# Layer passes of a graph and mixer kernel: rows normalised five tiles ahead in a ring of eight, and the next pass's first eight edge tiles fetched at the pass's end

## The edit

The ring of `h` grows from four tiles to eight. The scaling runs five tiles ahead of the product instead of two, the sum of squares six ahead instead of three, and both stand behind the transposed copies and the output of their step instead of before them. The loop of the layer pass covers eight tiles in place of four. At its end GpSimd waits for all stores of `h` and issues the first eight gathers of the following neighbour pass, into `got`, which now lives across the passes, with semaphores of their own; the neighbour passes z1 and z2 then start with the gather of tile 8. Pass z0 is as before.

```diff
--- before.py
+++ after.py
@@ -106,9 +106,10 @@
         eng.dma_start(tile[part, j0:j0 + 2, :], view).then_inc(sem, 16)
 
 
-def store_pair(eng, dram, tile, g, j0, sem):
+def store_pair(eng, dram, tile, g, j0, sem, at=None):
+    at = j0 if at is None else at
     for part, view in rows_of(dram, g, j0, j0 + 2):
-        eng.dma_start(view, tile[part, j0:j0 + 2, :]).then_inc(sem, 16)
+        eng.dma_start(view, tile[part, at:at + 2, :]).then_inc(sem, 16)
 
 
 class Pass:
@@ -646,7 +647,7 @@
     with Pass(nc, f"z{l}") as w:
 
         ahead = Weights(w, [arg["L0_gnn_W_self"][l + 1]], kept=k.w_self) if l < 2 else None
-        got = w.sb("got", [PT, T, D])
+        got = k.got
         split = [w.sb(f"split{i}", [PT, 2, D], F32R) for i in "hl"]
         same = w.sb("same", [PT, 2, PE1], F32R)
         first_run = w.sb("first_run", [P, 2, PE1])
@@ -655,7 +656,9 @@
         z = w.sb("z", [PT, J, D])
         pagg = [w.ps(f"pagg{i}") for i in range(2)]
         pz = [w.ps(f"pz{i}") for i in range(2)]
-        gathered = [w.sem(f"gathered{i}") for i in range(T)]
+        early = k.fetched if l else []
+        w.sems.extend(early)
+        gathered = early + [w.sem(f"gathered{i}") for i in range(len(early), T)]
         split_hi, split_lo, same_done, first_done, sum_full, carry_zero, agg_done, agg_hi, agg_lo, z_full, z_done = (w.sem(n) for n in (
             "split_hi", "split_lo", "same_done", "first_done", "sum_full", "carry_zero", "agg_done", "agg_hi", "agg_lo", "z_full", "z_done"))
         z_out = [w.sem(f"z_out{i}") for i in range(J)]
@@ -692,7 +695,7 @@
                     pool.indirect_dma_start(out=k.ps[l][:, :], in_offset=None, in_=z[:, q, :], compute_op=ALU.add,
                                             out_offset=bass.IndirectOffsetOnAxis(ap=k.rows[:, n:n + 1], axis=0)).then_inc(z_out[q], 16)
 
-            for n in range(AHEAD):
+            for n in range(len(early), AHEAD):
                 gather(n)
             for s in range(-2, T):
                 body(s, s % J)
@@ -787,19 +790,21 @@
 
     G = N // GT
     NT = G * J
-    SUM, NORM = 3, 2
+    SUM, NORM = 6, 5
+    U = 2 * J
+    k.fetched = [nc.alloc_semaphore(f"l{l}_fetched{i}") for i in range(U)]
     with Pass(nc, f"l{l}") as w:
         ahead = Weights(w, [arg["L0_gnn_W_neigh"][l]], kept=k.w_neigh)
         pin = w.sb("pin", [PT, J, D])
         junk = w.sb("junk", [PT, 2, D])
         ss, floor, rnorm = w.sb("ss", [PT, J]), w.sb("floor", [PT, J]), w.sb("rnorm", [PT, J])
-        h = w.sb("h", [PT, J, D])
+        h = w.sb("h", [PT, U, D])
         ht = [w.sb(f"ht{i}", [P, 2, C, PT], F32R) for i in "hl"]
         pout = w.sb("pout", [PT, J, D])
         pt = [w.ps(f"pt{i}") for i in range(2)]
         pp = [w.ps(f"pp{i}") for i in range(2)]
         p_in = [w.sem(f"p_in{i}") for i in range(2)]
-        h_out = [w.sem(f"h_out{i}") for i in range(2)]
+        h_out = [w.sem(f"h_out{i}") for i in range(J)]
         p_out = [w.sem(f"p_out{i}") for i in range(2)]
         ss_done, floor_done, rnorm_done, h_done = (w.sem(n) for n in ("ss_done", "floor_done", "rnorm_done", "h_done"))
         t_full, t_hi, t_lo, p_full, p_done = (w.sem(n) for n in ("t_full", "t_hi", "t_lo", "p_full", "p_done"))
@@ -812,7 +817,7 @@
             return not isinstance(n, int) or 0 <= n < NT
 
         def steps(eng, body):
-            tile_steps(eng, body, -SUM - 4, NT, G)
+            tile_steps(eng, body, -SUM, NT, NT // U, peeled=1, per=U)
 
         @block.sync
         def _(sp):
@@ -826,16 +831,15 @@
                     alone(sp, w.sp_waited)
                     if ok(n + J):
                         load_pair(sp, pin, k.ps[l - 1], group(n, jn) + 1, jn - 1, p_in[jn // 2])
-                    store_pair(sp, k.hs[l], h, group(n, jn), jn - 1, h_out[jn // 2])
+                    store_pair(sp, k.hs[l], h, group(n, jn), jn - 1, h_out[(j + NORM) % U // 2], (j + NORM) % U - 1)
                 if ok(s) and j % 2 == 1:
                     sp.wait_ge(p_done, s + 1)
                     alone(sp, w.sp_waited)
-                    store_pair(sp, k.ps[l], pout, group(s, j), j - 1, p_out[j // 2])
+                    store_pair(sp, k.ps[l], pout, group(s, j % J), j % J - 1, p_out[j % J // 2])
             for i in range(2):
                 load_pair(sp, pin, k.ps[l - 1], 0, 2 * i, p_in[i])
             steps(sp, body)
             for i in range(2):
-                sp.wait_ge(h_out[i], 32 * G)
                 sp.wait_ge(p_out[i], 32 * G)
 
         @block.gpsimd
@@ -850,17 +854,15 @@
                     pool.tensor_tensor(rnorm[:, jn:jn + 1], floor[:, jn:jn + 1], k.minus_half[0:PT, 0:1], ALU.pow).then_inc(rnorm_done, 1)
             steps(pool, body)
 
+            for i in range(J):
+                pool.wait_ge(h_out[i], 32 * (NT // U))
+            for n in range(len(k.fetched)):
+                pool.indirect_dma_start(out=k.got[:, n, :], out_offset=None, in_=k.hs[l][:, :],
+                                        in_offset=bass.IndirectOffsetOnAxis(ap=k.src[:, n:n + 1], axis=0)).then_inc(k.fetched[n], 16)
+
         @block.vector
         def _(dve):
             def body(s, j):
-                n, jn = s + SUM, (j + SUM) % J
-                if ok(n):
-                    dve.wait_ge(p_in[jn // 2], 32 * (group(n, jn) + 1))
-
-                    need(dve, ss_done, n - 1)
-                    need(dve, h_done, n - J + 1)
-                    dve.scalar_tensor_tensor(junk[:, jn % 2, :], pin[:, jn, :], 0.0, pin[:, jn, :], ALU.max, ALU.mult,
-                                             accum_out=ss[:, jn:jn + 1]).then_inc(ss_done, 1)
                 if isinstance(s, int) and 0 <= s - (NT - 2 * J) < C:
                     ahead.split_chunk_lo(dve, s - (NT - 2 * J))
                 m = s + 1
@@ -871,20 +873,21 @@
                                       ht[0][:, r, :, :].rearrange("p c t -> p (c t)").bitcast(F32), ALU.subtract).then_inc(t_lo, 1)
                 if ok(s):
                     dve.wait_ge(p_full, s + 1)
-                    need(dve, p_out[j // 2], 32 * group(s, j))
-                    dve.tensor_tensor(pout[:, j, :], pp[j % 2][0:PT, :], k.bias[0:PT, l, :], ALU.add).then_inc(p_done, 1)
+                    need(dve, p_out[j % J // 2], 32 * group(s, j % J))
+                    dve.tensor_tensor(pout[:, j % J, :], pp[j % 2][0:PT, :], k.bias[0:PT, l, :], ALU.add).then_inc(p_done, 1)
+                n, jn = s + SUM, (j + SUM) % J
+                if ok(n):
+                    dve.wait_ge(p_in[jn // 2], 32 * (group(n, jn) + 1))
+
+                    need(dve, ss_done, n - 1)
+                    need(dve, h_done, n - J + 1)
+                    dve.scalar_tensor_tensor(junk[:, jn % 2, :], pin[:, jn, :], 0.0, pin[:, jn, :], ALU.max, ALU.mult,
+                                             accum_out=ss[:, jn:jn + 1]).then_inc(ss_done, 1)
             steps(dve, body)
 
         @block.scalar
         def _(act):
             def body(s, j):
-                n, jn = s + NORM, (j + NORM) % J
-                if ok(n):
-                    act.wait_ge(rnorm_done, n + 1)
-
-                    need(act, t_full, n - J + 1)
-                    need(act, h_out[jn // 2], 32 * group(n, jn))
-                    act.activation(h[:, jn, :], pin[:, jn, :], ACT.Relu, scale=rnorm[:, jn:jn + 1]).then_inc(h_done, 1)
                 if isinstance(s, int) and 0 <= s - (NT - 2 * J) < C:
                     ahead.split_chunk_hi(act, s - (NT - 2 * J))
                 m = s + 1
@@ -894,6 +897,13 @@
 
                     need(act, p_full, m - 1)
                     act.activation(ht[0][:, r, :, :].rearrange("p c t -> p (c t)"), pt[r][:, 0:GT], ACT.Copy).then_inc(t_hi, 1)
+                n, jn, at = s + NORM, (j + NORM) % J, (j + NORM) % U
+                if ok(n):
+                    act.wait_ge(rnorm_done, n + 1)
+
+                    need(act, t_full, n - U + 1)
+                    need(act, h_out[at // 2], 32 * ((n - at) // U))
+                    act.activation(h[:, at, :], pin[:, jn, :], ACT.Relu, scale=rnorm[:, jn:jn + 1]).then_inc(h_done, 1)
             steps(act, body)
 
         @block.tensor
@@ -901,7 +911,7 @@
             def body(s, j):
                 m = s + 1
                 if ok(m):
-                    r, jm = (j + 1) % 2, (j + 1) % J
+                    r, jm = (j + 1) % 2, (j + 1) % U
                     pe.wait_ge(h_done, m + 1)
                     need(pe, t_lo, m - 1)
                     for c in range(C):
@@ -1531,6 +1541,7 @@
             k.w_neigh, k.w_self = ([held.enter_context(nc.sbuf_tensor(f"{n}_{i}", [P, C, D], F32R)) for i in "hl"]
                                    for n in ("w_neigh", "w_self"))
             build_attention_matrix(nc, k, arg, acc, m_hi, m_lo, N, E)
+            k.got = held.enter_context(nc.sbuf_tensor("got", [PT, T, D], F32))
             for l in range(3):
                 build_neighbours(nc, k, arg, l, N, E)
                 if l < 2:
```

## What the kernel has to compute

```python
def _L0_gnn_ref(x, src, dst, W_self, W_neigh, b):
    deg = jnp.maximum(segment_sum(ones_like(dst), dst, n), 1.0)[:, None]
    h = x
    for l in range(3):
        h_neigh = segment_sum(h[src], dst, n) / deg
        rst = jax.nn.relu(h @ W_self[l] + h_neigh @ W_neigh[l] + b[l])
        nrm = jnp.sqrt(jnp.sum(rst * rst, axis=-1, keepdims=True))
        h = rst / jnp.maximum(nrm, 1e-12)
    return h
xn = _layernorm(x)
x = x + _L0_gnn_ref(xn, ...) + _L0_mix_ref(xn[None], ...)[0]
x = x + _L0_ffn_ref(_layernorm(x)[None], ...)[0]
```

## Where the time went without the edit

| what | value |
|---|---|
| three runs | 2764.35 us median (2761.99 to 2769.81) |
| the profiled execution | 2769.09 us, span 2767.4 us |
| TensorE, VectorE, ScalarE, GpSimd busy | 92%, 62%, 38%, 42% of the span |
| TensorE busy in each 50 us from 1350 to 1550 us (pass l1) and from 1750 to 1950 us (pass l2) | 50.00 us, granted clock 1.00 |
| granted clock 1975 to 1990 us (start of pass z2) | 0.50 |
| granted clock 1990 to 1995 us | 0.86 |
| scaling into `h` (L887), pass l2's last | starts at 1959.0 us |
| GpSimd's gathers of 125 rows (L682) | 1.2 us each, 1.5 us apart |

### One profiled run, no edit

How to read it: one execution, slowest core, us unless ns; L and a number is a source line. 1 busy time by engine, 2 the same in 40 slices (tenths; PEclk the granted TensorE clock), 3 DMA queues, 4 the chain that set the end, 5 groups by cost and what they waited for, 6 DMA issues and landing times. The chain is left out here.

```text
span 2767.4 us, 46594 instructions
## 1 busy us (share of the span) xinstructions
PE 2544.4 (92%) x13418; PEld 2133.8 (77%) x13418; DVE 1726.2 (62%) x4108; ACT 1059.4 (38%) x2000; POOL 1163.6 (42%) x1423
## 2 busy tenths in 40 slices
PE   6999999999999999949799976999786999999998
PEld 5888888888888888837588865888664787877776
DVE  4554545545455454436455654555557999999997
ACT  2233232332323223224344433444335555555553
POOL 2443344433434334327222273222466555555551
PEclk9999999999999999969899988999897999999999
DMA  4223221132222322156677765777555343444431
GB/s 141 60 60 97 74 67 59 59 102 68 67 59 63 100 71 62 45 136 102 201 237 240 225 134 129 241 239 237 154 93 151 117 137 120 125 129 130 124 122 53
DMA packets 147023, 334.18 MB, mean 121 GB/s; under 512 B 61816, under 2 KB 61880, under 8 KB 144192
## 3 DMA queue, kind: packets, MB, share of 16 engines
q1 hardware_dynamic: 107264, 302.24, 35.9%
q0 software_dynamic: 39680, 31.02, 6.4%
HBM read 153.69 MB, written 179.25 MB: 120 GB/s over the span
## 5 line engine op out<-in xcount | busy, mean ns | idle before, releaser
L558 DVE SCALAR_TENSOR_TENSOR a_ztl<-a_ring,a_zb,a_zth 128x500 fp32r<-128x500 f32 x160 | 116.4, 737 | 348.1 <-ACT a_zth L471 348.1
L87 PE MATMUL l_pp<-w_self_h,l_hth 128*125 128x512 f32 x640 | 267.2, 418 | 0.5 <-DVE l_htl L870 0.3
L89 PE MATMUL a_ring<-a_xth,a_w_lo 128*128 128x500 f32 x640 | 254.1, 397 | 0.0
L89 PE MATMUL l_pp<-w_self_h,l_htl 128*125 128x512 f32 x640 | 253.9, 397 | 0.0
L88 PE MATMUL l_pp<-w_self_l,l_hth 128*125 128x512 f32 x640 | 253.2, 396 | 0.0
L87 PE MATMUL a_ring<-a_xth,a_w_hi 128*128 128x500 f32 x640 | 249.3, 390 | 4.2 <-issue 4.2
L88 PE MATMUL a_ring<-a_xtl,a_w_hi 128*128 128x500 f32 x640 | 249.1, 389 | 0.0
L875 DVE TENSOR_TENSOR l_pout<-l_pp,bias 125x512 f32<-125x512 f32 x160 | 110.6, 691 | 214.9 <-PE l_pp L89 214.9
L493 ACT ACTIVATE a_gz<-a_ring 125x256 f32<-125x256 f32 x320 | 122.2, 382 | 302.8 <-PE a_ring L89 302.5
L887 ACT ACTIVATE l_h<-l_pin,l_rnorm 125x512 f32<-125x512 f32 x160 | 115.8, 724 | 263.1 <-POOL l_rnorm L850 263.1
L848 POOL TENSOR_SCALAR l_floor<-l_ss 125x1 f32<-125x1 f32 x160 | 38.2, 239 | 395.3 <-DVE l_junk L862 395.3
(11 more groups left out here) (232 smaller groups left out, 7563.1 us busy)
## 6 DMA issues: line engine op xcount, KB each, us to landing
l_pin<-kept_p SPq DMA_DIRECT2D x80, 448.0 KB
kept_h<-l_h SPq DMA_DIRECT2D x80, 448.0 KB
kept_p<-l_pout SPq DMA_DIRECT2D x80, 448.0 KB
a_x<-in_x SPq DMA_DIRECT2D x20, 896.0 KB
kept_h<-a_xn SPq DMA_DIRECT2D x40, 448.0 KB
kept_p<-a_pout SPq DMA_DIRECT2D x40, 448.0 KB
kept_phi_q<-a_phq SPq DMA_DIRECT2D x40, 448.0 KB
d_pin<-kept_p SPq DMA_DIRECT2D x40, 448.0 KB
```

The lines of the kernel that those rows point to most:

```text
L87: pe.matmul(out, a_hi, b_hi, start=first, stop=False)
L89: return pe.matmul(out, a_lo, b_hi, start=False, stop=last)
L558: dve.scalar_tensor_tensor(zt[1][:, m, :], ring[m][:, 0:GT], zb[:, i, m:m + 1], zt[0][:, m, :].bitcast(F32), ALU.add, ALU.subtract).then_i ...
```

## A guess before measuring

TensorE was taken as always busy inside the layer passes, so only pass boundaries could move: 2 x (-6.0 + 5.1) = -1.8 us, with up to 1 us per pass perhaps lost again. It expected 2763 us, range 2755 to 2770.

## On the chip

Slower: a run takes 0.74% more time than it did.

The kernel after takes 2785.89 us (median of six, 2782.17 to 2789.57), beside 2764.68 us before. The ratio is 1.0074, with a 95% interval of 1.0063 to 1.0085: slower by about 21 us. The profiled execution took 2783.43 us, with a span of 2781.7 us; the profiled span of before was 2767.4 us, so the two traces show 14.3 us of the difference.

What follows compares the result with a forecast made beforehand.

Steps and rivals of the forecast that it cites:

- the list of terms: At the pass boundaries, two of each kind: a wait removed before z2's first split, a delay added at layer pass starts.
- The way to the slow side: Gathers compete with the last stores of p: layer pass ends slip 3 us, layer start delay reaches 7 us, about 2772 us.
- The steady layer pass: Inside the layer passes TensorE is busy in all of each 50 us, so scaling further ahead buys nothing.
- The late first product: At a layer pass start, VectorE sums tiles 0 to 4 before tile 0's low part; first product 5.1 us later.
- TensorE's lower clock: TensorE idles once more before the late first product, at a clock that was half after idling: up to 1 us per pass.
- The earlier gathers: At the start of z2, rows already in the buffer let the split follow the barrier, taking away 5.8 to 6.3 us.
- The sum at the boundaries: Two boundaries of each kind: 2 x (-6.0 + 5.1) = -1.8 us.

## Afterwards

### Why the prediction was wrong

**Main cause.** The prediction said 2763 us, no change; the kernel took 2785.89 us. The loss lies in pass d, whose source the change doesn't touch. The layer passes' loops grew from four to eight tiles and their start changed, which makes VectorE's program 58 instructions longer ahead of pass d. Pass d's VectorE loop of 311 instructions (19.9 kB) then lies elsewhere in memory, and each jump back has to wait until its first instructions are fetched anew: VectorE stood idle five times, 14.4 us in all, before the first operation of the body, and the instruction queue moved 25 packets in 350 us of the loop where it had moved one. VectorE was busy 97% of that stretch before, so almost nothing can take its gaps up; the span grew by 14.3 us. With 58 idle instructions added to the kernel before, and nothing else changed, the ratio was 1.0074, as for the whole change; with 70 more added to the kernel after, which puts the loop one full packet of 8192 bytes behind its old place, the ratio fell to 1.0011 (0.9997 to 1.0024); with 128 added to the kernel before it was 1.0003 (0.9987 to 1.0019).

The Trainium skill, Runtime: NRT & Kernel Launch, section "Instruction fetch mechanics", has the rule behind this: "A taken branch whose target isn't in the current 2-page window forces a DMA fetch of the target page before execution can continue". The trace agrees, with gaps of 2.5 to 3.3 us at the jump. The page says that crossing a boundary without a jump is mostly hidden, and this too fits: five packets came in a turn, and the gap in the middle of a turn is 0.3 us, while those over 1 us stand at the jump alone. The page gives blocks of 16 KiB. The packets of this queue had 8192 bytes (25 packets, 0.20 MB); whether one or two of them make a block, no run here separates.

**The failed step: the list of terms.** The prediction looked for everything that the change could move at the boundaries of the layer and neighbour passes. It had no term for the code behind them. How many instructions each engine's stream gains or loses, and which loops stand behind that place, belonged in the sum as a risk. What the runs showed in its place is a cost of 0.74% that comes with the place of pass d's loop alone. The way to the slow side that was named, gathers that compete with the last stores of p for 2772 us, is another mechanism. It came about too, as told below, but the boundaries as a whole cost 3 us, and not the 21 that were measured.

**The steady layer pass: right.** It was said to gain nothing. TensorE is busy 50.00 us in each 50 us from 1350 to 1550 us in both traces.

**The late first product: right.** It was said that VectorE would take the sums of five tiles before the low part of the first, and that the fifth must be loaded anew, so that the first product moves by 5.1 us. It moved from 1334.19 to 1339.03 us, 4.84 us. (Its times of 1332.7 us and 4.7 us add up to 1337.4 us, and not to 1337.8 as it has it; so summed the forecast is 4.7 us.) VectorE waited 5.78 us for that load, and TensorE 4.80 us for VectorE. At the start of l2 the first product moved from 1710.49 to 1714.90 us. It was also said that the late start may cost up to 1 us per pass by TensorE's lower clock. That was not seen: from their first product to their last output the two layer passes were 0.8 and 0.6 us shorter than before.

**The earlier gathers: right in kind, too large.** A gain of 5.8 to 6.3 us per boundary was forecast. The rows did stand in the buffer, and ScalarE's first split no longer waited for a DMA. But TensorE's idle time before z2 fell only from 13.39 to 10.10 us, by 3.3 us (a timeline row of before, then of after):

```profile
1982.41 0.47 PE L738 MATMUL z_pagg<-z_same,z_splith 125*128 125x126 f32 x1 [13.39 <-DVE z_same L775]
```
```profile
1982.93 0.47 PE L741 MATMUL z_pagg<-z_same,z_splith 125*128 125x126 f32 x1 [10.10 <-DVE z_same L778]
```

The pass's end became longer. From the end of the last output to the first operation behind the barrier (VectorE's memset) 4.46 us went by before and 7.85 us after:

```profile
1981.41 0.48 DVE L783 MEMSET z_agg<- 128x504 f32 x1 [7.85 <-PEq L131]
```

SyncE joins the barrier when the last store of `p` has landed. Its wait for that store was 2.3 us at the end of l2 before and 5.6 us after (2.3 and 5.8 us at the end of l1):

```profile
SPq L839 <- DMA kept_p<-l_pout: 2.3, 1, 2.3
```
```profile
SPq L843 <- DMA kept_p<-l_pout: 5.6, 1, 5.6
```

The gathers were still under way then. From 1974 to 1980 us their queue moved 483 packets and the queue of the store 154, and the DMA engines were busy 98% of the time from 1973 to 1976 us:

```profile
q0 software_dynamic: 483, 0.61, 40.5%
q1 hardware_dynamic: 154, 0.51, 22.9%
```

So the step that failed here is that the end of the layer pass was taken to stand where it stood. The prediction named the gathers against the last stores of `p`, with 3 us at each pass's end, but only as the way to the slow side, and the sum had it at nothing; it came at 3.3 and 3.5 us. The kernel after with 70 added instructions shows it again (5.7 and 5.8 us), and the kernels before with 58 and with 128 keep 2.3 us at both ends. No run moved the gathers alone, so that they are what holds the store up is read from the traces.

The gathers were also later than said. The last scaling was forecast near 1950 us and the end of the gathers near 1969 us; the scaling ran at 1956.67 us, and the gathers were issued from 1961.61 to 1972.36 us. The scaling came 6.8 us earlier in its pass, and not 9 us, and the pass had itself started 4.4 us later. At the l1 to z1 boundary TensorE's idle time fell by 4.8 us, from 14.91 to 10.12 us, but there the kernel before is unsteady: its padded builds show 16.84 and 14.50 us.

**The sum at the boundaries: near zero, in part by luck.** The forecast was -1.8 us. At z2's last scatter both kernels stand at 2063.3 us, but agreement that close is chance, as the traces of the three padded kernels, on another chip, have it at 2061.2, 2061.4 and 2059.4 us. With the loop moved on to a good place the change costs 3 us, with an interval of -1 to +7 us. The two late first products cost 4.8 and 4.4 us where 5.1 were forecast, and the earlier gathers gave back 3.3 and 4.8 us where 6.0 were forecast.

**What stays open.** The 95% interval of the change's ratio is 17 to 24 us, and the five gaps of the profiled execution are 14.4 us. The rest need not come from the boundaries: the kernels before with 58 and with 128 added instructions are alike there, and their medians are 20.4 us apart with gaps of 15.2 us. In their traces pass d, from the first to the last start of the loop body's first operation, took 634.4 and 617.9 us, 16.5 us apart. So the bad place costs somewhat more than its large gaps, of which the small gaps in the middle of the turns are a part (1.4 us in five turns); what the remainder is was not followed. Why exactly this place is bad was not mapped: only shifts of 0, 58 and 128 instructions were run.

### What to carry to other kernels

An edit that changes how many instructions an engine has ahead of a long loop can change that loop's time with not a line of the loop touched. When a pass slows whose source is the same, compare the instruction queues' packets in that stretch, and look for idle time with the cause "issue" before the first operation of the loop body; then add idle instructions to the old kernel until its loop lies as in the new one, and see whether the loss comes with them. And when work is run further ahead, write down the order of each engine's first steps: an engine that serves in order may have to wait for a buffer's second filling before it can serve the first tile. Fetches that are put ahead of a barrier share the DMA engines with the last stores that the barrier waits for, so look at when those stores land.

### What the runs showed of the hardware

- The place of VectorE's loop alone is worth 0.74%: 58 idle instructions ahead of it cost 1.0074 (1.0051 to 1.0097), 128 cost nothing that shows (1.0003, 0.9987 to 1.0019). VectorE stands idle for 2.5 to 3.7 us at each of the ten jumps back in the two kernels that have it badly placed.
- A loop that lies well needs hardly a fetch: one packet in 350 us before, against 25 after, five in a turn.
- With eight gathers issued in the last 12 us of a pass, SyncE waited 5.6 and 5.8 us for its last store to land, against 2.3 us without them. The barrier came 3.4 us later after the last output (7.85 against 4.46 us), and of the 5.8 to 6.3 us that the gathers were to take off the start of z2, 3.3 us were kept.
